# GpSimd waits for each edge column's two gathers to land, and the edge batches are split 21, 46 and 17 over three stages

## The chip, the cores and the metric

The kernel runs on one core of one Trainium2 chip. The metric is device time in microseconds (us) of one execution, here the median of several. TensorE (PE) multiplies matrices, VectorE (DVE) and ScalarE (ACT) work elementwise, GpSimd (POOL) issues the indirect DMAs, SyncE (SP) issues the plain ones. A profile is one execution recorded by the hardware; its times run from its first instruction.

## The reference

A network of two layers over a graph of 1250 nodes with 1024 features. The change lies in the graph attention of layer 0. Cut to that:

```
edge_index = jnp.stack([src, dst])                # 21250 edges
loop = jnp.arange(n); src = concat([src, loop]); dst = concat([dst, loop])
xl = (x @ Wl).reshape(n, H, D)                    # H = 4 heads of 64
xr = (x @ Wr).reshape(n, H, D)
msg = xl[src] + xr[dst]
act = jnp.where(msg > 0, msg, NEG_SLOPE * msg)
e = jnp.einsum('ehd,hd->eh', act, att)            # one score per edge and head
m = jax.ops.segment_max(e, dst); p = jnp.exp(e - m[dst])
out = segment_sum(p / segment_sum(p)[dst] * xl[src], dst) @ W_up
x = x + out + linear_attention(xn)
```

After it come a mixture of experts, a second graph layer with a second linear attention, and a second mixture of experts.

## The kernel before, in words

The program is a row of phases, and every phase ends with a barrier of all engines: the next one starts when the last engine and the last awaited DMA of the one before are done. Each engine has its own instruction stream, written in Python in program order, and executes it in order; a `wait_ge` in a stream holds back all that stands behind it in that stream.

The 21250 edges lie on 128 partitions in 168 **columns** of 128 edges. Two columns are a **batch**, so there are 84 batches. For each column GpSimd issues two gathers (`gather`, L520 to L525): 128 rows of 260 numbers of `xl`, picked by the source node, into `gl`, and 128 rows of `xr`, picked by the target node, into `gr`. For each batch VectorE computes the scores in four instructions (`step`, L579 to L592) after a wait on the semaphore of that batch's gathers, `s_g[slot]`. Then GpSimd scatters each column's scores, 128 times 4 numbers, to the matrix `scores` in device memory (`scatter`, L527 to L532); each scatter waits for the landing of the one before it. The buffers are a ring of `RING` = 6 batches, and GpSimd gathers `AHEAD` = 5 batches ahead of the batch that its loop has reached. Each DMA adds 16 to its semaphore when it has landed, so a column's pair adds 32.

These batches are spread over three stages, whose main work has nothing to do with them:

- the **counting stage** (`count_phase`), which builds the adjacency counts with matmuls of one-hot tiles while SyncE is still filling `scores` with a constant. GpSimd first issues 5 batches of gathers, then runs its loop over batches 0 to `COUNT_BATCHES` - 1 = 23. The first 8 iterations gather only. Before the first scatter come 10 small direct DMAs for the diagonal.
- the **attention stage** (`mix_phase`), linear attention in 8 slabs of 128 columns. GpSimd's loop runs over 48 batches. VectorE does an edge step at six places of each slab, `EDGE_AFTER`. In the first seven iterations after the counting stage GpSimd scatters two batches each, so that its scatters catch up from 8 batches behind the gathers' loop to one (`written`, L543).
- the **output stage** (`output_phase`), the attention's output product, with the last 12 batches. VectorE has 18 places for edge steps there. After the last scatter GpSimd waits until all have landed.

The loop in `gpsimd` (L547 to L569) issues, for each column of an iteration, the two gathers of the batch that lies 5 ahead and then one scatter.

Of the kernel before, what the change touches and what calls it, by code (L numbers as in the profile page):

```python
# [16 lines left out]
D = 1024  # L17
# [272 lines left out]
HD = HID // HEADS  # L290
# [3 lines left out]
EB = 2  # L294
BATCHES = -(-EDGE_COLS // EB) + 1
ET = EB * BATCHES
RING = 6
AHEAD = 5
LAG = 8
COUNT_BATCHES = 24  # L300
E_N = 8
EARLY = CHUNKS[2][0] // R
DEEP = 3
ROWS = 4
TREE_END = 80
SLAB_BATCHES = 6
MIX_END = COUNT_BATCHES + SLAB_BATCHES * (D // (2 * HD))
PAIRS = EDGES // (2 * R)
KH = HID // P
XW = HD + 2  # L310
# [158 lines left out]
class Edges:  # L469
# [50 lines left out]
    def gather(self, pool, b, j):  # L520
# [3 lines left out]
        for row, (buf, x) in enumerate(((self.gl, self.xl), (self.gr, self.xr))):  # L524
            pool.indirect_dma_start(buf[:, slot, j, :], None, x, self.at(row, EB * b + j)).then_inc(self.s_g[slot], 16)  # L525

    def scatter(self, pool, b, j):  # L527
        if j == 0:
            pool.wait_ge(self.s_e, b + 1)
        k = EB * b + j  # L530
        pool.wait_ge(self.s_sc, 16 * (T + 1) + 16 * k)
        pool.indirect_dma_start(self.scores, self.at(2, k), self.e[:, k, :], None).then_inc(self.s_sc, 16)  # L532
# [10 lines left out]
    def written(self, b):  # L543

        return max(0, b + 1 - max(1, LAG - max(0, b - COUNT_BATCHES)))

    def gpsimd(self, pool, first, end):  # L547
        if first == 0:
            pool.wait_ge(self.s_cell, 1)
            for b in range(AHEAD):  # L550
                for j in range(EB):
                    self.gather(pool, b, j)
        for b in range(first, end):
            done = range(self.written(b - 1) if b else 0, self.written(b))
            if 0 in done:
                self.diagonal(pool)
            for j in range(EB):
                if b + AHEAD < BATCHES:
                    self.gather(pool, b + AHEAD, j)
                for d in done[:1]:  # L560
                    self.scatter(pool, d, j)
            for d in done[1:]:
                for j in range(EB):
                    self.scatter(pool, d, j)
        if end == BATCHES:
            for d in range(self.written(end - 1), end):
                for j in range(EB):
                    self.scatter(pool, d, j)
            pool.wait_ge(self.s_sc, 16 * (T + 1) + 16 * ET)  # L569
# [145 lines left out]
def count_phase(nc, ident, at, deg_inv, heavy, counts, edges):  # L715
    spans, node, local, ends, nil, pm = counts.spans, counts.node, counts.local, counts.ends, counts.nil, counts.pm
    TURN = HOTS_DEEP
    with Phase(nc, "count") as ph:
# [14 lines left out]
        with nc.Block() as block:  # L733
            @block.sync
            def _(sp):
                counts.fill.issue(sp, len(counts.fill.left))
                for t in range(T):
                    sp.wait_ge(s_sb, t + 1)
                    move_rows(sp, at[t], a_tr, s_st)
                sp.wait_ge(s_st, LANDED * T)  # L740

            @block.gpsimd
            def _(pool):
                edges.gpsimd(pool, 0, COUNT_BATCHES)

            @block.vector
            def _(dve):
# [4 lines left out]
                for t in range(T):  # L752
                    lo, num, base = spans(dve, t)
                    with dve.Fori(0, num) as i:
                        for j in range(TURN):
# [3 lines left out]
                                              ALU.is_equal).then_inc(s_hot, 1)  # L759
                    while todo.u < COUNT_BATCHES * (t + 1) // T:  # L760
                        todo.step()
# [558 lines left out]
EDGE_AFTER = (("q", 0), ("kv", 1), ("kv", 4), ("kv", 7), ("q", 1), ("q", 2))  # L1320
# [4 lines left out]
def mix_phase(nc, name, act_hi, act_lo, wq, wk, wv, biases, sum_eps, flip, ident, mixt, output, edges=None):  # L1325
# [8 lines left out]
    flat = [(-1, "w", c) for c in W_ORDER]  # L1334
# [12 lines left out]
    with Phase(nc, name) as ph:  # L1347
# [60 lines left out]
        with nc.Block() as block:  # L1408
# [45 lines left out]
            def _(pool):  # L1454
# [3 lines left out]
                if edges is not None:  # L1458
                    edges.gpsimd(pool, COUNT_BATCHES, MIX_END)

            @block.vector
            def _(dve):
# [5 lines left out]
                def start(g, kind, j):  # L1468
                    if kind == "kv" and has_y:
                        U = unit(g, kind, j)  # L1470
                        if j == 0:
                            dve.wait_ge(s_bias, 32 * g + 32)
                        dve.wait_ge(s_kv, T * g + j + 1)
                        room(U)
                        dve.tensor_tensor(y[0:R, U % 3, 0:2 * PAIR], bank[bank_of((g, kind, j))][0:R, 0:2 * PAIR],
                                          bias_kv[:, :], ALU.add).then_inc(s_y, 1)
# [39 lines left out]
                def finish(g, kind, j):  # L1516
                    if kind in ("kv", "q"):
                        U, (p, n) = unit(g, kind, j), width(kind, j)
                        dve.wait_ge(s_hi, U + 1)
                        if kind == "q":  # L1520
                            o = CHUNKS[j][0]
                            dve.tensor_tensor(q[1][:, o:o + n], y[:, U % 3, 0:n], q[0][:, o:o + n].bitcast(F32),
                                              ALU.subtract).then_inc(s_lo, 1)
                        elif has_y:
                            dve.tensor_tensor(kv[1][:, j, 0:n], y[0:R, U % 3, 0:n], kv[0][:, j, 0:n].bitcast(F32),
                                              ALU.subtract).then_inc(s_lo, 1)
                        else:
                            dve.tensor_tensor(kv[1][:, j, 0:PAIR], y[0:R, U % 3, 0:PAIR],
                                              kv[0][:, j, 0:PAIR].bitcast(F32), ALU.subtract)
                            dve.tensor_tensor(kv[1][:, j, PAIR:n], bank[bank_of((g, kind, j))][0:R, PAIR:n],  # L1530
                                              kv[0][:, j, PAIR:n].bitcast(F32), ALU.subtract).then_inc(s_lo, 1)
                    elif kind == "n" and g < SLABS - 1:
                        o, n = CHUNKS[j]
                        dve.wait_ge(s_rec, NC * g + j + 1)
                        dve.tensor_tensor(num[:, o:o + n], bank[bank_of((g, "n", j))][:, 0:n], num[:, o:o + n], ALU.mult) \  # L1535
                           .then_inc(s_num, 1)
                    elif kind == "pair":
                        dve.wait_ge(s_shi, g + 1)
                        dve.tensor_tensor(sums[1][:, :], sums_f[:, :], sums[0][:, :].bitcast(F32), ALU.subtract) \
                           .then_inc(s_slo, 1)  # L1540
# [9 lines left out]
                dve.wait_ge(s_zero, 1)  # L1550
                todo = edges.turns(dve, COUNT_BATCHES) if edges is not None else None
                for i in range(len(flat) + 2):
                    if i < len(flat):
                        start(*flat[i])
                    first = 2 <= i and flat[i - 2][1] == "pair"
                    if first:
                        finish(*flat[i - 2])
                    if 1 <= i <= len(flat):
                        middle(*flat[i - 1])
                    if i >= 2 and not first:  # L1560
                        finish(*flat[i - 2])
                    if todo is not None and i < len(flat) and flat[i][1:] in EDGE_AFTER:
                        todo.step()

            @block.scalar
# [216 lines left out]
def output_phase(nc, name, act_hi, act_lo, mixt, output, ident, resid, dst, edges=None, turn=None, load=None):  # L1782
# [10 lines left out]
    with Phase(nc, name) as ph:  # L1793
# [33 lines left out]
        with nc.Block() as block:  # L1827
# [43 lines left out]
            def _(pool):  # L1871
                pool.memset(nil[:, :], 0.0).then_inc(s_nil, 1)
                if edges is not None:
                    edges.gpsimd(pool, MIX_END, BATCHES)

            @block.vector
            def _(dve):
                def split(g, c):
                    dve.wait_ge(s_whi, WC * g + c + 1)
                    whole, (hi, lo) = chunk(c, g % 2)  # L1880
                    dve.tensor_tensor(lo, whole, hi.bitcast(F32), ALU.subtract).then_inc(s_wlo, 1)
# [8 lines left out]
                for c in range(WC):  # L1890
                    split(0, c)
                todo = edges.turns(dve, MIX_END) if edges is not None else None
                for _ in range(2):
# [221 lines left out]
def before_steps(ph, nc):  # L2115
# [25 lines left out]
    def tensor(pe, out, mask):  # L2141
# [4 lines left out]
        return ins  # L2146

    return ones, gpsimd, vector, ready, tensor


# [8 lines left out]
def pick_steps(ph, nc, prob, s_prob, most):  # L2159
# [47 lines left out]
    def vector(dve):  # L2207
# [29 lines left out]
        dve.wait_ge(s_picked, 1)  # L2237

    return picked, b_tensor, gpsimd, tensor, vector


# [1255 lines left out]
```

## Time and profile before

| What | Value |
|---|---|
| median of 3 runs | 3112.68 us (3111.89 to 3115.27) |
| the profiled execution's own time | 3115.25 us |
| span of its trace | 3113.6 us |
| mean granted TensorE clock | 0.911 of full speed |
| TensorE busy | 2670.2 us, 86% of the span |
| VectorE busy | 1624.4 us, 52% |
| ScalarE busy | 947.8 us, 30% |
| GpSimd busy | 806.2 us, 26% |

The busy shares are means over stages that have different limits. Which engine ends a stage is read from the timeline at the end of that stage: the instruction after which only the barrier follows.

### The profile page before, as it was taken

Reading aid. Unit: us, or ns where it says so; the run is one execution under the profiler, and the core shown is the slowest. Engines: PE = TensorE matmul, PEld = TensorE weight load, DVE = VectorE, ACT = ScalarE, POOL = GpSimd, SP = SyncE. Lnnn points to the kernel's source line nnn. Section 1 sums busy time; section 2 is a strip of 40 time slices with the busy share of each in tenths; the row PEclk is TensorE's granted clock in tenths of the full one; section 3 lists DMA queues with packets and bytes.
Section 4 is the critical chain, followed back from the end, with each engine's and each line's share of the span. In section 5 each row is a group of like instructions: output and inputs, shape, how many; then the busy total and the mean of one; then the engine's idle time right before and its main releaser. Section 6 shows DMA issues by size and latency. Waiting matters only on the chain. (4 is left out here: it accounts for less than half of the span.)

```text
span 3113.6 us, 51737 instructions
## 1 busy us (share of the span) xinstructions
PE 2670.2 (86%) x19258; PEld 2519.8 (81%) x19258; DVE 1624.4 (52%) x3227; ACT 947.8 (30%) x1933; POOL 806.2 (26%) x790
## 2 busy tenths in 40 slices
PE   3877599999694988599968999899999989998278
PEld 3755499999694887488858999899998989998267
DVE  7377477777643875655535222254546232227455
ACT  4266433333202553054412000143434020011043
POOL 0177657777640332122110000000000000001244
PEclk6889799999896997599979999999999999999589
DMA  9683423333547971277654111111104551124173
GB/s 212 148 214 91 119 70 112 104 119 98 156 135 176 225 202 53 73 213 200 177 118 117 45 43 31 51 55 32 58 29 122 160 159 60 59 77 131 28 266 123
DMA packets 221773, 362.95 MB, mean 117 GB/s; under 512 B 38358, under 2 KB 164950, under 8 KB 220299
## 3 DMA queue, kind: packets, MB, share of 16 engines
q1 hardware_dynamic: 185117, 278.93, 32.3%
q0 software_dynamic: 36432, 80.98, 10.2%
q8 instruction: 148, 2.42, 0.3%
q14 instruction: 76, 0.62, 0.1%
HBM read 272.99 MB, written 98.18 MB: 119 GB/s over the span
## 5 line engine op out<-in xcount | busy, mean ns | idle before, releaser
L317 PE MATMUL mix_bank<-mix_wkv_hi,layer_act_hi 128*125 128x256 f32 x1280 | 360.7, 282 | 0.0
L318 PE MATMUL mix_bank<-mix_wkv_lo,layer_act_hi 128*125 128x256 f32 x1280 | 359.3, 281 | 0.0
L319 PE MATMUL mix_bank<-mix_wkv_hi,layer_act_lo 128*125 128x256 f32 x1280 | 359.0, 280 | 0.0
L317 PEld LDWEIGHTS mix_bank<-mix_wkv_hi,layer_act_hi 128*125 128x125 f32 x1280 | 237.7, 186 | 1.1 <-DVE sums_num L1535 0.3
L318 PEld LDWEIGHTS mix_bank<-mix_wkv_lo,layer_act_hi 128*125 128x125 f32 x1280 | 238.1, 186 | 0.2
L319 PEld LDWEIGHTS mix_bank<-mix_wkv_hi,layer_act_lo 128*125 128x125 f32 x1280 | 237.9, 186 | 0.0
L525 POOL DMA_INDIRECT edge_gl<-xl,edge_idx x168 | 174.8, 1040 | 197.4 <-POOLq L68 131.4
L532 POOL DMA_INDIRECT scores<-edge_e,edge_idx x168 | 179.5, 1069 | 138.4 <-DMA scores<-edge_e,edge_idx 92.4
L317 PE MATMUL out_bank<-out_w_hi,layer_act_hi 128*125 128x256 f32 x640 | 185.3, 289 | 9.4 <-DVE layer_act_lo L1900 7.2
L2977 PE MATMUL sage_pagg<-sage_z_hi,sage_cnt 125*125 125x256 f32 x800 | 192.7, 281 | 0.0
L2977 PE MATMUL sage_pagg<-sage_z_lo,sage_cnt 125*125 125x256 f32 x800 | 192.6, 281 | 0.0
L317 PE MATMUL sage_pz<-sage_wn_hi,layer_act_hi 128*125 128x256 f32 x640 | 182.5, 285 | 8.3 <-DVE sage_wn_lo L2789 7.6
L317 PE MATMUL sage_pown<-sage_ws_hi,layer_act_hi 128*125 128x256 f32 x640 | 181.0, 283 | 4.9 <-DVE sage_ws_lo L2789 4.9
L525 POOL DMA_INDIRECT edge_gr<-xr,edge_idx x168 | 168.5, 1003 | 51.2 <-issue 50.9
L318 PE MATMUL out_bank<-out_w_lo,layer_act_hi 128*125 128x256 f32 x640 | 181.6, 284 | 0.0
L319 PE MATMUL out_bank<-out_w_hi,layer_act_lo 128*125 128x256 f32 x640 | 181.3, 283 | 0.0
L318 PE MATMUL sage_pz<-sage_wn_lo,layer_act_hi 128*125 128x256 f32 x640 | 181.2, 283 | 0.0
L319 PE MATMUL sage_pz<-sage_wn_hi,layer_act_lo 128*125 128x256 f32 x640 | 180.8, 283 | 0.0
L318 PE MATMUL sage_pown<-sage_ws_lo,layer_act_hi 128*125 128x256 f32 x640 | 180.1, 281 | 0.0
L319 PE MATMUL sage_pown<-sage_ws_hi,layer_act_lo 128*125 128x256 f32 x640 | 180.0, 281 | 0.0
L844 PE MATMUL count_pa<-count_hot_s,count_hot_d 125*125 125x416 bf16 (+1 forms) x624 | 132.7, 373 | 28.9 <-DVE count_hot_s L758 24.1
L317 PE MATMUL mix_bank<-layer_act_hi,mix_wq_hi 128*128 128x416 f32 (+1 forms) x384 | 138.1, 360 | 13.8 <-DVE mix_wq_lo L1495 13.8
(554 smaller groups left out, 7519.3 us busy)
## 6 DMA issues: line engine op xcount, KB each, us to landing
ffn_raw<-in_L_ffn_w_dram SPq DMA_DIRECT2D x16, 2048.0 KB, 12.6
scores<-targets_hole SPq DMA_DIRECT2D x40, 546.9 KB
gat_sc<-scores SPq DMA_DIRECT2D x10, 2187.5 KB
ffn_raw<-in_L_ffn_W_dram SPq DMA_DIRECT2D x16, 1024.0 KB, 7.3
mix_raw<-in_L_mix_w_qkv_dram SPq DMA_DIRECT2D x24, 512.0 KB
sage_cnt<-at SPq DMA_DIRECT2D x20, 546.9 KB
layer_slab<-in_L_gnn_W_neigh_dram SPq DMA_DIRECT2D x8, 1024.0 KB, 5.7
layer_slab<-in_L_gnn_W_self_dram SPq DMA_DIRECT2D x8, 1024.0 KB, 5.5
```

The costliest lines, as they stand in the source:

```text
L317: pe.matmul(out, lhs[0], rhs[0], start=first, stop=False)
L318: pe.matmul(out, lhs[0], rhs[1], start=False, stop=False)
L319: return pe.matmul(out, lhs[1], rhs[0], start=False, stop=last)
L525: pool.indirect_dma_start(buf[:, slot, j, :], None, x, self.at(row, EB * b + j)).then_inc(self.s_g[slot], 16)
L532: pool.indirect_dma_start(self.scores, self.at(2, k), self.e[:, k, :], None).then_inc(self.s_sc, 16)
L844: ins = pe.matmul(pa[:, c, 0:n], hot_d[:, j, :], hot_s[:, j, o:o + n], start=False, stop=False)
L2977: ins = pe.matmul(pagg[u % 2][:, 0:SLAB], cnt[:, t, k, :], z[s][:, k, :], start=(k, s) == (0, 0), stop=(k, s) == (T - 1, 1))
```

## The change

A new method `landed` waits until both gathers of a column have landed; GpSimd calls it after each column's pair, in the prologue and in the loop. The numbers of batches per stage become 21, 46 and 17, and a guard ends VectorE's steps in the attention stage after 46.

```
-COUNT_BATCHES = 24
+COUNT_BATCHES = 21
-SLAB_BATCHES = 6
-MIX_END = COUNT_BATCHES + SLAB_BATCHES * (D // (2 * HD))
+MIX_END = COUNT_BATCHES + 46

+    def landed(self, pool, b, j):
+        pool.wait_ge(self.s_g[b % RING], 32 * EB * (b // RING) + 32 * (j + 1))

             for b in range(AHEAD):
                 for j in range(EB):
                     self.gather(pool, b, j)
+                    self.landed(pool, b, j)
...
                 if b + AHEAD < BATCHES:
                     self.gather(pool, b + AHEAD, j)
+                    self.landed(pool, b + AHEAD, j)
                 for d in done[:1]:
                     self.scatter(pool, d, j)
...
-                    if todo is not None and i < len(flat) and flat[i][1:] in EDGE_AFTER:
+                    if todo is not None and i < len(flat) and flat[i][1:] in EDGE_AFTER and todo.u < MIX_END:
                         todo.step()
```

How the instructions stand in their streams, with what each waits for in brackets (line numbers of the changed kernel differ by a few). First GpSimd, the prologue in the counting stage; `edge_gl` and `edge_gr` are the gathers' buffers, `edge_g0` the semaphore of ring slot 0. Before:

```order
L525 DMA edge_gl<-xl,edge_idx 128x260 [waits edge_cell]
L525 DMA edge_gr<-xr,edge_idx 128x260
L525 DMA edge_gl<-xl,edge_idx 128x260
L525 DMA edge_gr<-xr,edge_idx 128x260
L525 DMA edge_gl<-xl,edge_idx 128x260
L525 DMA edge_gr<-xr,edge_idx 128x260
```

With the change:

```order
L524 DMA edge_gl<-xl,edge_idx 128x260 [waits edge_cell]
L524 DMA edge_gr<-xr,edge_idx 128x260
L524 DMA edge_gl<-xl,edge_idx 128x260 [waits edge_g0]
L524 DMA edge_gr<-xr,edge_idx 128x260
L524 DMA edge_gl<-xl,edge_idx 128x260 [waits edge_g0]
L524 DMA edge_gr<-xr,edge_idx 128x260
```

The order is the same; from the second column on, the first gather of a column waits for the landing of the column before.

Second, GpSimd in the attention stage, an iteration that scatters two batches (`edge_sc` counts landed scatters, `edge_e` scored batches). Before:

```order
L525 DMA edge_gl<-xl,edge_idx 128x260 [waits edge_e]
L525 DMA edge_gr<-xr,edge_idx 128x260
L532 DMA scores<-edge_e,edge_idx 1562500x4 [waits edge_sc,edge_e]
L525 DMA edge_gl<-xl,edge_idx 128x260
L525 DMA edge_gr<-xr,edge_idx 128x260
L532 DMA scores<-edge_e,edge_idx 1562500x4 [waits edge_sc]
L532 DMA scores<-edge_e,edge_idx 1562500x4 [waits edge_sc,edge_e]
L532 DMA scores<-edge_e,edge_idx 1562500x4 [waits edge_sc]
```

With the change, the first such iteration:

```order
L524 DMA edge_gl<-xl,edge_idx 128x260 [waits edge_e]
L524 DMA edge_gr<-xr,edge_idx 128x260
L535 DMA scores<-edge_e,edge_idx 1562500x4 [waits edge_sc,edge_e,edge_g3]
L524 DMA edge_gl<-xl,edge_idx 128x260
L524 DMA edge_gr<-xr,edge_idx 128x260
L535 DMA scores<-edge_e,edge_idx 1562500x4 [waits edge_sc,edge_g3]
L535 DMA scores<-edge_e,edge_idx 1562500x4 [waits edge_sc,edge_e]
L535 DMA scores<-edge_e,edge_idx 1562500x4 [waits edge_sc]
```

Here the wait for the gathers stands at the scatter behind them.

Third, VectorE in the last slab of the attention stage. Before, the last two edge steps of that slab stand there (L587 to L591):

```order
L587 TENSOR_TENSOR edge_gl<-edge_gl,edge_gr 128x520 [waits edge_g4]
L588 SCALAR_TENSOR_TENSOR edge_gl<-edge_gl,edge_attb 128x2x256 [waits edge_link]
L590 TENSOR_REDUCE edge_e<-edge_gl 128x8 [waits edge_link]
L591 TENSOR_TENSOR edge_e<-edge_e,edge_gl 128x8 [waits edge_link]
L1490 SCALAR_TENSOR_TENSOR sums_y<-mix_bank,mix_bias_more,mix_ex 128x416 [waits const_zero,targets_span]
L1525 TENSOR_TENSOR mix_kv_lo<-sums_y,mix_kv_hi 125x256 [waits targets_nil]
L587 TENSOR_TENSOR edge_gl<-edge_gl,edge_gr 128x520 [waits edge_g5]
L588 SCALAR_TENSOR_TENSOR edge_gl<-edge_gl,edge_attb 128x2x256 [waits edge_link]
L590 TENSOR_REDUCE edge_e<-edge_gl 128x8 [waits edge_link]
L591 TENSOR_TENSOR edge_e<-edge_e,edge_gl 128x8 [waits edge_link]
L1490 SCALAR_TENSOR_TENSOR sums_y<-mix_bank,mix_bias_more,mix_ex 128x416 [waits const_zero,targets_span]
```

With the change the same stretch has none, and the two steps are done in the output stage:

```order
L1495 SCALAR_TENSOR_TENSOR sums_y<-sums_y,mix_ex 125x128 [waits targets_span]
L1530 TENSOR_TENSOR mix_kv_lo<-sums_y,mix_kv_hi 125x256 [waits targets_nil]
L1495 SCALAR_TENSOR_TENSOR sums_y<-mix_bank,mix_bias_more,mix_ex 128x416 [waits const_zero,targets_span]
L1530 TENSOR_TENSOR mix_kv_lo<-sums_y,mix_kv_hi 125x256 [waits targets_nil]
L1495 SCALAR_TENSOR_TENSOR sums_y<-mix_bank,mix_bias_more,mix_ex 128x416 [waits const_zero,targets_span]
L1527 TENSOR_TENSOR mix_q_lo<-sums_y,mix_q_hi 128x416 [waits targets_nil]
```

The attention stage's last two places for steps stay empty; its GpSimd loop has two iterations fewer, the counting stage's three fewer, the output stage's five more.

## Rows read from the trace of the kernel before

**Rows 1.** Page, costliest groups: GpSimd gathers and scatters, count, busy, mean ns.
```profile
L525 POOL DMA_INDIRECT edge_gl<-xl,edge_idx x168 | 174.8, 1040 | 197.4 <-POOLq L68 131.4
...
L532 POOL DMA_INDIRECT scores<-edge_e,edge_idx x168 | 179.5, 1069 | 138.4 <-DMA scores<-edge_e,edge_idx 92.4
...
L525 POOL DMA_INDIRECT edge_gr<-xr,edge_idx x168 | 168.5, 1003 | 51.2 <-issue 50.9
```

**Rows 2.** GpSimd timeline, counting: start, duration, instruction, [idle before it, releaser].
```profile
137.80 1.14 POOL L525 DMA_INDIRECT edge_gl<-xl,edge_idx  x1 [131.43 <-POOLq L68]
...
212.14 5.58 POOL L540 DMA_DIRECT2D scores<-layer_loops  x10
...
219.51 1.23 POOL L525 DMA_INDIRECT edge_gl<-xl,edge_idx  x1 [1.29 <-DVE edge_e L591]
...
360.42 1.00 POOL L532 DMA_INDIRECT scores<-edge_e,edge_idx  x1 [0.30 <-issue]
...
368.68 0.20 POOL L1455 MEMSET mix_one<- 125x128 f32 x1 [7.26 <-POOLq L68]
```

**Rows 3.** GpSimd timeline, attention and start of output.
```profile
393.15 0.99 POOL L532 DMA_INDIRECT scores<-edge_e,edge_idx  x1 [1.91 <-DMA scores<-edge_e,edge_idx]
...
395.53 0.97 POOL L532 DMA_INDIRECT scores<-edge_e,edge_idx  x1 [1.39 <-DMA scores<-edge_e,edge_idx]
...
509.70 0.97 POOL L525 DMA_INDIRECT edge_gl<-xl,edge_idx  x1 [0.30 <-issue]
510.97 0.95 POOL L525 DMA_INDIRECT edge_gr<-xr,edge_idx  x1 [0.31 <-issue]
512.23 1.00 POOL L532 DMA_INDIRECT scores<-edge_e,edge_idx  x1 [0.30 <-issue]
...
807.90 1.00 POOL L532 DMA_INDIRECT scores<-edge_e,edge_idx  x1 [0.30 <-issue]
...
813.82 0.52 POOL L1872 MEMSET out_nil<- 128x512 bf16 x1 [4.92 <-POOLq L68]
```

**Rows 4.** Windows: length, busy PE, PEld, DVE, ACT, POOL, clock, DMA, GB/s.
```profile
511.60:512.00 0.40, 0.40 (x6) 0.40 (x5) 0.30 (x1) 0.00 (x0) 0.32 (x1) 1.00 0.49 187
...
512.40:512.80 0.40, 0.40 (x6) 0.40 (x5) 0.40 (x2) 0.37 (x3) 0.40 (x1) 1.00 0.72 136
512.80:513.20 0.40, 0.40 (x6) 0.40 (x5) 0.40 (x1) 0.32 (x2) 0.40 (x1) 1.00 0.45 176
513.20:513.60 0.40, 0.40 (x5) 0.40 (x5) 0.36 (x2) 0.00 (x0) 0.10 (x2) 1.00 0.07 21
```

**Rows 5.** SyncE and VectorE timeline: last instruction of each stage.
```profile
343.68 5.86 SPq L38 DMA_DIRECT2D at<-count_a_tr  x4
...
795.57 0.59 DVE L1511 COPY sums_y<-mix_bank 128x416 f32<-128x416 f32 x1 [0.55 <-PE mix_bank L319]
...
950.50 0.83 SPq L38 DMA_DIRECT2D part<-out_res  x2
```

**Rows 6.** GpSimd timeline, output and start of the next stage.
```profile
904.85 0.97 POOL L532 DMA_INDIRECT scores<-edge_e,edge_idx  x1 [6.84 <-DMA scores<-edge_e,edge_idx]
...
934.36 0.97 POOL L532 DMA_INDIRECT scores<-edge_e,edge_idx  x1 [1.40 <-DMA scores<-edge_e,edge_idx]
...
956.22 0.17 POOL L1065 MEMSET gat_vals<- 125x80 f32 x1 [20.89 <-POOLq L68]
```

**Rows 7.** Longer stretches, the same columns.
```profile
150.00:190.00 40.00, 31.30 (x146) 21.65 (x144) 30.85 (x58) 25.26 (x76) 31.16 (x30) 0.83 1.08 276
650.00:700.00 50.00, 50.00 (x373) 49.62 (x372) 38.16 (x73) 18.19 (x47) 37.85 (x38) 1.00 0.39 115
960.00:1100.00 140.00, 100.90 (x694) 93.99 (x695) 97.28 (x162) 66.73 (x47) 33.68 (x26) 0.77 0.94 221
```

**Rows 8.** VectorE timeline, attention: the same edge step in two slabs.
```profile
600.96 0.69 DVE L587 TENSOR_TENSOR edge_gl<-edge_gl,edge_gr 128x520 f32<-128x520 f32 x1
...
652.97 0.69 DVE L587 TENSOR_TENSOR edge_gl<-edge_gl,edge_gr 128x520 f32<-128x520 f32 x1
```

## Prediction

> **What bounds the kernel now.** The profiled execution took 3115.25 us, 2.57 above the median of 3112.68; its span is 3113.6. A change under 0.2% (6.2 us) can't be told from none here. TensorE is busy 86% of the span, so the shares alone would put the bound there. I read the timeline at the end of each stage that handles edges instead, because a stage ends with its last engine.
>
> Counting: SyncE's last stores are issued by 349.54 [rows 5], but GpSimd's last scatter ends at 361.42, and the next stage starts 7.3 us after that [rows 2]. Attention: VectorE is done at 796.16 [rows 5], GpSimd at 808.90, 12.7 us later, and the next stage starts 4.9 us on [rows 3]. Output: here SyncE is last, at 951.33 [rows 5]. GpSimd ends at 935.33, and its next instruction starts 20.9 us later [rows 6]; had GpSimd been last, some 7.4 would have followed, so it has about 13.5 us to spare. GpSimd, busy 26% of the span, thus already ends two of the three stages. Whatever lengthens its stream lengthens them, with next to no cover.
>
> What is that stream? A column costs two gathers and a scatter, 1.04 + 1.00 + 1.07 us [rows 1], each after 0.30 us of idling [rows 3]: 4.01 us. As a test, 72 columns lie between the scatters at 512.23 and 807.90 [rows 3], 4.11 each.
>
> **The price of a wait.** The change adds 168 waits, one per column. Let W be the time from the end of a column's second gather to GpSimd's next instruction; it is 0.30 now. No gather is waited for on GpSimd before, so W is bounded.
>
> From below: a scatter that waits for the scatter just before it starts 1.39 us after that one's end [rows 3]. A scatter moves 2 KB, a gather 128 rows of 1040 bytes, 133 KB, so W is at least 1.4. From above: the scatter waited for at 393.15 was issued right behind a gather pair, 0.30 after it, took 1.00, and had landed 1.91 later [rows 3]: 3.2 us in which the pair and a scatter behind it got through. Between the ends I look at one column. Its second gather ends at 511.92 [rows 3]. The DMA share is 0.72 and 0.45 in the next stretches to 513.20 and only 0.07 after [rows 4], so the data itself flows for 1.3 us after the issue and most of its 133 KB moves in some 0.7 us, which the 2 KB of the scatter don't need. So 1.4 + 0.7 = 2.1, and I take **W = 2.2**, since other transfers share the engines in the attention stage (share 0.39 [rows 7]).
>
> The Trainium skill, "DMA: Bandwidth & Descriptors", section "Anatomy of one DMA — SWDGE (gpsimd) path", says that a DMA issued by GpSimd costs a fixed 2.0 us or so, mostly confirmation that the last byte has landed, plus its bytes at 436 GB/s. An estimate from that page is 2.3 us for a gather, and the sum below would be 17 us longer. The trace agrees in kind, but its 1.39 for a scatter lies below the page's fixed part.
>
> Busy stretches cost more. While SyncE fills `scores`, the DMA share is 1.08 at 276 GB/s [rows 7]; in the output stage one scatter's landing held GpSimd for 6.84 us [rows 6]. Between 2.2 and 6.8 I take 4.5 for the 10 columns of the prologue and for half of the output stage's 24.
>
> **The sum.** A column with its scatter now costs 4.01 - 0.30 + W = 5.91 us, one without a scatter 2.34 + W (1.04 + 0.30 + 1.00). Landing waits of scatters mostly vanish into W, as the pair is issued after the scatter that is waited for.
>
> Counting, 52 columns in place of 58, from 137.80 [rows 2]: prologue 10 x 6.84 = 68.4; 16 without scatter x 4.54 = 72.6; the diagonal's DMAs 7.4, as from 212.14 to 219.51 [rows 2]; 26 x 5.91 = 153.7. End at 439.9 instead of 361.4: **+78.5**. Six columns fewer are in that, some 24 us. Moving them alone would save only 9, as SyncE's stores then end the stage.
>
> Attention, 92 columns in place of 96: 92 x 5.91 = 543.7; 14 extra scatters of the catching up, which follow a scatter, 2.4 each [rows 3], 33.6; memsets 0.7. That is 578.0, against 440.2 from 368.68 [rows 2] to 808.90 [rows 3]: **+137.8**. What stands behind the wait is the scatter, the next gathers, and through them VectorE's steps: a slab takes 52.0 us now [rows 8], and 12 columns will take GpSimd 70.9. The lead of five batches, 5 x 52.0 / 6 = 43 us, is lost after two or three slabs; then VectorE stands at its edge step, TensorE runs out of freed banks behind it, and both follow GpSimd. TensorE's time is covered, since GpSimd still ends the stage.
>
> Output, 24 columns in place of 14: 24 x (3.71 + 3.35) = 169.4, with W the mean of 4.5 and 2.2; 12 scatters without gathers at 2.95 (ten steps from 904.85 to 934.36 [rows 6]), 35.4; memset 0.7. That is 205.5 against 121.5 from 813.82 [rows 3] to 935.33 [rows 6]: +84.0, less the 13.5 to spare: **+70.5**. The ten columns that moved here are what eats the spare time.
>
> The guard in VectorE's loop and the two empty places at the end of the attention stage cost and save nothing on the path: GpSimd ends that stage. The scores are the same, and the stages after the output stage read them unchanged.
>
> Sum: 78.5 + 137.8 + 70.5 = 286.8. From 3115.25 that gives 3402.1; less 2.57 for the median, **3399**.
>
> Bounds: W of 1.4 to 3.2 on 146 quiet columns is -117 to +146, and 2.2 to 6.8 on 22 busy ones -51 to +53, so 3232 to 3598 in all. For the forecast itself I hold W within 1.8 to 2.7 and the busy ones within half their bounds, since data still flows at 1.3 us: 3317 to 3498.
>
> **Rivals.** (1) A gather lands as fast as a scatter: W 1.4 to 1.8, and no more in the busy stretches. For it speaks that both go through the same queue; against it, rows 4. The sum is then 119 to 178: 3232 to 3291, at W = 1.6 some 3261.
>
> (2) TensorE becomes the bound because its clock falls. In the attention stage the clock is granted in full, 2.4 GHz, with TensorE busy throughout [rows 7]. With the change it has work for 52.0 of 70.9 us and waits in between. In the graph attention's last stage, where it waits often too, it was granted 0.77 [rows 7], a mix of 1.2 and 2.4 GHz; 52.0 / 0.77 = 67.5, still covered. Below 52.0 / 70.9 = 0.73 the clock decides: at 0.60 a slab takes 86.7, 15.8 more in each of 7.7 slabs, +121: 3520. Against it: a TensorE that is the bound has no gaps, and would be granted the full clock again. The Trainium skill, "TensorE: Matmul & The Clock Gate", section "HAM oscillation — how this bites in real kernels", describes this: waits for data between short bursts of matmuls put the array back to 1.2 GHz. By that rule the time is the 3520.
>
> (3) Landing is at its upper bound everywhere, W 3.2 and 6.8: 3500 to 3598.
>
> (4) Not slower: the wait is free, because a pair has landed by the time the next instruction could start. Then the counting stage ends 9 us earlier and the attention stage 12.7, at VectorE's 796.16. The output stage gets ten more columns, which the spare 13.5 and its own waits hide in part: 40 - 13.5 = 27 at worst. So -22 to +5, say 3104. The point is W: under about 0.5 us the waits cost nothing in sum. Against it stands 1.39 us for 2 KB [rows 3]. That the added wait were met at once, by increments of another column, is excluded by its count: it asks for exactly those of its own column, and the stream shows it ahead of the next gather.
>
> **How the numbers follow.** Forecast 0.73, (1) 0.10, (2) 0.08, (3) 0.07, (4) 0.02. The range 3260 to 3520 leaves out the lower half of (1), (4), most of (3) and the worse half of (2), under 0.2. Faster by over 0.2% is half of (4), 0.01; within 0.2% the other half, 0.01; slower 0.98.
>
> **What would show it.** GpSimd idles 1.9 to 2.5 us behind each second gather in the attention stage, with the gather's landing as releaser; a column there takes 5.9; the three stages end on GpSimd near 440, 1025 and 1236, and it is last in each; VectorE waits for gathers from the third slab on. Wrong if columns stay near 4.1, if VectorE or TensorE ends the attention stage, or if the granted clock in it is under 0.73.

## The result and the profile after the change

The changed kernel took 3427.94 us (median of 9 runs, 3423.86 to 3437.37), the kernel before 3112.29 (10 runs, 3105.71 to 3126.28). The ratio is 1.101, 95% interval 1.0991 to 1.103: 315.7 us slower, where 286.8 were forecast (3399). The profiled execution of the change took 3451.42 us, 23.5 above its median; stage lengths below are of that execution.

First the page's costliest groups, which answer to [rows 1]:

```profile
L535 POOL DMA_INDIRECT scores<-edge_e,edge_idx x168 | 186.2, 1109 | 414.1 <-DMA edge_gr<-xr,edge_idx 367.8
...
L524 POOL DMA_INDIRECT edge_gl<-xl,edge_idx x168 | 170.4, 1014 | 261.9 <-POOLq L68 130.7
...
L592 DVE TENSOR_TENSOR edge_gl<-edge_gl,edge_gr 128x520 f32<-128x520 f32 x84 | 58.6, 698 | 337.4 <-DMA edge_gr<-xr,edge_idx 337.1
```

The work is the same: 168 scatters of 1.1 us and, of the gathers, 168 of `xl` at 1.0. New is the idle time ahead of it. GpSimd idles 414.1 us in front of scatters instead of 138.4 [rows 1], and 367.8 of it ends when a gather lands. VectorE's first edge instruction waits for the same landings, 337.1 us in all.

Now GpSimd's timeline in the attention stage. It answers to the stretch from 509.70 in [rows 3], where each idle time was 0.30:

```profile
702.83 0.98 POOL L535 DMA_INDIRECT scores<-edge_e,edge_idx  x1 [2.12 <-DMA edge_gr<-xr,edge_idx]
...
708.44 1.32 POOL L535 DMA_INDIRECT scores<-edge_e,edge_idx  x1 [2.11 <-DMA edge_gr<-xr,edge_idx]
710.07 0.97 POOL L524 DMA_INDIRECT edge_gl<-xl,edge_idx  x1 [0.30 <-issue]
711.34 0.95 POOL L524 DMA_INDIRECT edge_gr<-xr,edge_idx  x1 [0.30 <-issue]
...
715.55 0.98 POOL L535 DMA_INDIRECT scores<-edge_e,edge_idx  x1 [3.26 <-DMA edge_gr<-xr,edge_idx]
...
721.15 1.32 POOL L535 DMA_INDIRECT scores<-edge_e,edge_idx  x1 [2.09 <-DMA edge_gr<-xr,edge_idx]
...
855.95 1.32 POOL L535 DMA_INDIRECT scores<-edge_e,edge_idx  x1 [2.12 <-DMA edge_gr<-xr,edge_idx]
```

W, the idle time from the end of a column's second gather to GpSimd's next instruction, stands in the brackets of the scatters: 2.1 us mostly, now and then more. From the scatter at 702.83 to that at 855.95 lie 25 columns, 6.12 us each (4.11 before, 5.91 forecast).

The ends of the stages, in the timelines of GpSimd, TensorE and VectorE; they answer to [rows 2, 3, 5, 6]:

```profile
449.82 0.98 POOL L535 DMA_INDIRECT scores<-edge_e,edge_idx  x1 [2.14 <-DMA edge_gr<-xr,edge_idx]
456.59 0.20 POOL L1460 MEMSET mix_one<- 125x128 f32 x1 [5.78 <-POOLq L68]
...
1063.34 0.98 POOL L535 DMA_INDIRECT scores<-edge_e,edge_idx  x1 [2.10 <-DMA edge_gr<-xr,edge_idx]
1068.26 0.52 POOL L1877 MEMSET out_nil<- 128x512 bf16 x1 [3.93 <-POOLq L68]
...
1274.09 0.97 POOL L535 DMA_INDIRECT scores<-edge_e,edge_idx  x1 [1.41 <-DMA scores<-edge_e,edge_idx]
1284.92 0.17 POOL L1070 MEMSET gat_vals<- 125x80 f32 x1 [9.87 <-POOLq L68]
...
1026.27 0.36 PE L318 MATMUL mix_bank<-mix_q_hi,mix_sums_lo 128*128 128x416 f32 x1
...
1242.43 1.41 DVE L1919 TENSOR_TENSOR out_res<-out_bank,out_res 125x256 f32<-125x256 f32 x4
```

GpSimd is last in all three stages, in attention 37.7 us behind TensorE, in output 31.2 behind VectorE and 30.4 behind the issue of SyncE's last store (1244.70). The stages take 319.5, 611.7 and 216.7 us instead of 230.9, 445.1 and 142.4. Those are 329.4 of the 336.2 by which the two profiled executions differ, so the loss lies in the three stages with the waits.

The prologue, GpSimd's timeline at its second, sixth, seventh, eighth and tenth column [rows 2 for its start before]; the bracket is the W of the column before:

```profile
146.74 1.19 POOL L524 DMA_INDIRECT edge_gl<-xl,edge_idx  x1 [7.25 <-DMA edge_gr<-xr,edge_idx]
...
187.04 1.13 POOL L524 DMA_INDIRECT edge_gl<-xl,edge_idx  x1 [8.27 <-DMA edge_gr<-xr,edge_idx]
...
194.75 1.29 POOL L524 DMA_INDIRECT edge_gl<-xl,edge_idx  x1 [5.33 <-DMA edge_gr<-xr,edge_idx]
...
199.39 0.94 POOL L524 DMA_INDIRECT edge_gl<-xl,edge_idx  x1 [2.10 <-DMA edge_gr<-xr,edge_idx]
...
209.15 1.09 POOL L524 DMA_INDIRECT edge_gl<-xl,edge_idx  x1 [2.12 <-DMA edge_gr<-xr,edge_idx]
```

Here W is 7 to 8 us five times, then 5.3, and then 2.1 to 2.9. SyncE's timeline has this beside it, the fill of `scores`, whose last DMA is issued at 186.10:

```profile
136.28 49.82 SPq L38 DMA_DIRECT2D scores<-targets_hole  x36
```

### The profile page after: what moved, and what is told of

Read it like the earlier page. It is cut to its first block and busy times, and to the rows that moved or that the text cites. A ratio compares the mean times of both kernels' runs of the same rounds, so it can differ in the third digit from the quotient of the medians.

```text
span 3449.6 us, 51816 instructions
## 1 busy us (share of the span) xinstructions
PE 2720.9 (79%) x19258; PEld 2563.3 (74%) x19258; DVE 1623.7 (47%) x3227; ACT 947.2 (27%) x1933; POOL 805.4 (23%) x790
## 5 line engine op out<-in xcount | busy, mean ns | idle before, releaser
L535 POOL DMA_INDIRECT scores<-edge_e,edge_idx x168 | 186.2, 1109 | 414.1 <-DMA edge_gr<-xr,edge_idx 367.8
L592 DVE TENSOR_TENSOR edge_gl<-edge_gl,edge_gr 128x520 f32<-128x520 f32 x84 | 58.6, 698 | 337.4 <-DMA edge_gr<-xr,edge_idx 337.1
```

What stands on the lines that cost most here:

```text
L592: link(dve.tensor_tensor(gl, gl, gr, ALU.add))
```

## The experiments

The theory: every landing that GpSimd is made to wait for, with nothing issued meanwhile, is paid in full, at 2.1 us in a quiet stretch and more beside bulk transfers. The rivals: the split makes the difference; the wait instruction itself costs; something of the start, not the fill, makes the prologue dear. Every diff is against the changed kernel. Stage lengths, from GpSimd's first instruction of a stage to its first of the next, are read from each kernel's timeline. E9's counting stage is read from 185.86 on, so GpSimd's standstill ahead of it is not in it:

| Kernel | waits on gathers | counting | attention | output | ratio to before |
|---|---|---|---|---|---|
| before | 0 | 230.9 | 445.1 | 142.4 | 1 |
| the change | 168 | 319.5 | 611.7 | 216.7 | 1.101 |
| E1 old split | 168 | 349.7 | 633.6 | 161.0 | 1.107 |
| E2 split, no waits | 0 | 217.9 | 430.2 | 167.6 | 1.0005 |
| E3 one wait a batch, late | 83 | 217.3 | 426.6 | 167.7 | 1.0005 |
| E4 one wait a batch, at once | 84 | 260.7 | 513.8 | 187.9 | 1.0455 |
| E5 attention's waits only | 92 | 220.4 | 607.0 | 165.0 | 1.0591 |
| E6 scatter ahead of the wait | 168 | 281.9 | 476.3 | 184.3 | 1.0414 |
| E7 wait behind every gather | 336 | 411.0 | 778.3 | 261.6 | 1.2018 |
| E8 interleaved scatters, split 22, 48, 14 | 0 | 223.5 | 430.1 | 144.4 | 0.9939 |
| E9 prologue after the fill | 168 | 287.0 | 611.2 | 216.5 | 1.1116 |
| E10 no waits in the prologue | 158 | 284.8 | 606.0 | 216.9 | 1.0954 |
| E11 split 22, 48, 14 | 0 | 224.2 | 450.8 | 142.1 | 0.9987 |
| E12 interleaved scatters, old split | 0 | 229.2 | 430.6 | 144.0 | 0.9964 |

**E1 and E2: the two halves of the change apart.** E1 keeps the waits and takes back the split:

```
-COUNT_BATCHES = 21
+COUNT_BATCHES = 24
-MIX_END = COUNT_BATCHES + 46
+MIX_END = COUNT_BATCHES + 48
```

> The waits with the split of before, 24, 48 and 12. Theory (exposed landing: 168 waits on GpSimd, each from the second gather's end to its landing, and GpSimd ends every stage): the number of waits is the same, so the time stays near that of the change, 3415 to 3440 us; the counting and attention stages get longer, by some 37 and 25 us, and the output stage shorter by as much. Rival (the split is what costs, the waits are hidden): near 3112 us.

Measured 3434.43 us, ratio 1.107 (1.1032 to 1.1109). Against the change, counting and attention are 30.2 and 21.9 us longer and output 55.7 shorter. E2 keeps the split and removes both calls of `landed`:

```
                     self.gather(pool, b, j)
-                    self.landed(pool, b, j)
...
                     self.gather(pool, b + AHEAD, j)
-                    self.landed(pool, b + AHEAD, j)
```

> The split 21, 46 and 17 without the waits. Theory: within -22 and +5 us of before, 3090 to 3118, as the counting stage ends with SyncE's stores 9 us earlier, the attention stage with VectorE 12.7 us earlier, and the output stage up to 27 us later. Rival (the split is what costs): near 3428 us.

Measured 3105.66 us, ratio 1.0005 (0.9986 to 1.0024). The split alone costs nothing that can be told in sum: counting and attention shrink by 13.0 and 14.9 us, output grows by 25.2. The waits alone cost all of it. Beside the waits the split saves some 0.6%, and by the two intervals, 1.0991 to 1.103 and 1.1032 to 1.1109, which just miss each other, anything from next to nothing to 1.2%.

**E3 and E4: is it the wait, or the landing?** Each wait is for a whole batch; E4 has 84, E3 has 83, as nothing waits for the last batch there. In E4 it stands right behind the batch's last pair:

```
-        pool.wait_ge(self.s_g[b % RING], 32 * EB * (b // RING) + 32 * (j + 1))
+        if j == EB - 1:
+            pool.wait_ge(self.s_g[b % RING], 32 * EB * (b // RING) + 32 * (j + 1))
```

In E3 it stands behind the next batch's first pair, a scatter and a pair later in the columns that have a scatter, and asks for the batch before:

```
-        pool.wait_ge(self.s_g[b % RING], 32 * EB * (b // RING) + 32 * (j + 1))
+        if j == 0 and b:
+            pool.wait_ge(self.s_g[(b - 1) % RING], 32 * EB * ((b - 1) // RING + 1))
```

> Split of the change; in place of the 168 waits one per batch, placed behind the first pair of the next batch, so that GpSimd waits for gathers that it issued some 4 us before (2.6 us in the prologue, where no scatter lies between). Theory (the exposed landing time costs, 2.5 us of it in quiet stretches): nearly nothing but some 5 us on each of the prologue's 4 waits; 3095 to 3140 us. Rival (a semaphore wait between indirect DMAs costs by itself, by breaking up GpSimd's pipeline): half of the change's loss, 3260 to 3290 us.

> Split of the change; GpSimd waits once per batch for both columns' gathers, right behind them, so 84 waits in place of 168. Theory: each wait exposes the landing of the last gather alone, so about half of the loss, 3250 to 3300 us. With the run before, which has as many waits, it tells the place of a wait from their number: theory 130 us and more between the two, rival (a wait costs by itself) none.

E3: 3104.26 us, ratio 1.0005 (0.9985 to 1.0025). E4: 3246.76, 1.0455 (1.0413 to 1.0497). Their number differs by one, their times by 142.5 us. GpSimd's waits say why. E3, then E4, with total us, times and the longest:

```profile
POOL edge_gl L524 <- DMA edge_gr<-xr,edge_idx: 28.5, 6, 5.2
```

```profile
POOL scores L536 <- DMA edge_gr<-xr,edge_idx: 182.8, 71, 7.8
...
POOL edge_gl L524 <- DMA edge_gr<-xr,edge_idx: 47.0, 12, 7.5
```

In E4 83 of the 84 idle here, (182.8 + 47.0) / 83 = 2.8 us each. In E3 77 of the 83 find the rows landed. The other six idle 28.5 us, all in the counting stage, and still that stage is no longer than in E2 (217.3 and 217.9 us). GpSimd's waits in E2's counting stage show what they replace, a wait for VectorE to free a buffer:

```profile
POOL edge_gl L524 <- DVE edge_e L594: 28.0, 8, 14.6
```

In E3 this wait is 0.3 us. So an exposed landing is paid only as far as GpSimd would not have waited for something else.

**E5: one stage alone.** The prologue's call is removed, and the loop's is limited:

```
-                    self.landed(pool, b + AHEAD, j)
+                    if first == COUNT_BATCHES:
+                        self.landed(pool, b + AHEAD, j)
```

> Waits in the attention stage alone (92 columns); counting and output stage as without waits, split 21, 46 and 17. Theory (each exposed landing is paid on GpSimd's stream, stage by stage): the split without waits was 3105.7 us; 92 columns at W = 2.5 instead of 0.30 add 202 us to GpSimd's stream there, of which some 13 may replace slack, so the attention stage goes from 430 to about 612 us (what it is with all waits), and the whole to about 3105.7 + 182 = 3288 us, ratio 1.055 to 1.063; counting stays near 218, output near 168. Rival (stages share the cost, a late ring from the prologue is what makes the attention stage long): without the prologue's waits the attention stage starts with a full ring and costs clearly less, under 580 us, ratio under 1.05.

Measured 3289.62 us, ratio 1.0591 (1.0543 to 1.0638). Attention takes 607.0 us, nearly what it takes with all waits, and the other two nearly what they take in E2. The stages add up, but not all of the waiting is new: the 92 waits idle 226.6 us, some 199 more than 0.30 each, and the stage is 176.8 us longer than in E2. GpSimd's waits for the landing of scatters and for VectorE's edge steps fell meanwhile, from 52.6 us in E2's stage to 24.4. A ring that the prologue left empty is not what makes attention long.

**E6: work under the wait.** The scatter goes between the pair and its wait:

```
                     self.gather(pool, b + AHEAD, j)
-                    self.landed(pool, b + AHEAD, j)
                 for d in done[:1]:
                     self.scatter(pool, d, j)
+                if b + AHEAD < BATCHES:
+                    self.landed(pool, b + AHEAD, j)
```

> The same 168 waits, but in the loop a column's scatter is issued between its two gathers and their wait. Theory (what costs is GpSimd's idle time until the landing): in the about 142 columns with a scatter, its 0.30 + 1.07 us now run while the gathers land, so W falls by 1.37 us in each, 195 us in all: 3428 - 195 = 3233 us, ratio 1.035 to 1.05; the prologue is as long as with the change, and the wait shows about 1.1 us in front of the next gather instead of 2.5 in front of the scatter. Rival (the wait instruction itself, or the landing, which a scatter in the same queue lengthens by as much as it hides): no gain, 3400 to 3440 us.

Measured 3231.29 us, ratio 1.0414 (1.0365 to 1.0464): the theory's 3233. GpSimd's timeline in attention:

```profile
650.77 0.95 POOL L524 DMA_INDIRECT edge_gr<-xr,edge_idx  x1 [0.31 <-issue]
652.03 0.99 POOL L535 DMA_INDIRECT scores<-edge_e,edge_idx  x1 [0.30 <-issue]
653.79 0.97 POOL L524 DMA_INDIRECT edge_gl<-xl,edge_idx  x1 [0.78 <-DMA edge_gr<-xr,edge_idx]
```

From the pair's end to the next gather it is 0.30 + 0.99 + 0.78 = 2.07 us, W again, with a scatter inside (2.03 and 2.11 in the columns beside it). The scatter does not lengthen the landing here; it hides 1.29 us of it. I had put the rest at 1.1; it is about 0.8 in these columns and 0.90 in the mean of the stage (68.5 us in 76 waits).

**E7: twice the waits.** `gather` waits behind its first row source too:

```
             pool.indirect_dma_start(buf[:, slot, j, :], None, x, self.at(row, EB * b + j)).then_inc(self.s_g[slot], 16)
+            if row == 0:
+                pool.wait_ge(self.s_g[slot], 32 * EB * (b // RING) + 32 * j + 16)
```

> 336 waits: also behind the first gather of each pair. Theory (each gather that is waited for pays its own landing, some 2.2 us in quiet stretches less the 0.30 of before, and more beside the fill): 168 x 2.0 = 336 us more than the change, and 10 first gathers of the prologue at up to 5 us instead of 2: 3760 to 3800 us, ratio 1.20 to 1.23. Rival (a landing's price comes mostly from the pair's bytes: one gather alone lands in half the time): W falls to about 1.4 for each gather, so the pair costs 2 x 1.1 = 2.2 more than before instead of 2.2: hardly above the change, 3430 to 3560 us, ratio 1.10 to 1.145.

Measured 3735.35 us, ratio 1.2018 (1.1964 to 1.2071): the ratio that the theory expected, the time 25 us under its range, the rival far off. The timeline in attention:

```profile
903.20 0.94 POOL L524 DMA_INDIRECT edge_gr<-xr,edge_idx  x1 [2.16 <-DMA edge_gl<-xl,edge_idx]
906.29 0.99 POOL L537 DMA_INDIRECT scores<-edge_e,edge_idx  x1 [2.15 <-DMA edge_gr<-xr,edge_idx]
```

A gather waited for by itself takes 2.16 us to land here, about the same as the second of a pair (2.11 in the change). W is the price of one landing, not of a pair's bytes.

**E9 and E10: the prologue.** E9 holds the prologue back until the fill has landed:

```
             pool.wait_ge(self.s_cell, 1)
+            pool.wait_ge(self.fill.s_fill, self.fill.count)
             for b in range(AHEAD):
```

> The change, and GpSimd starts its prologue only when SyncE's fill of scores has landed, near 190 us instead of 137. Theory (the prologue's landings of 7 to 8 us are the fill's doing, since they fall to 2.1 to 2.9 when SyncE's last fill DMA is issued): all ten prologue columns now idle 1.9 to 3 us behind their second gather; 26 columns without scatters at 4.6 us end near 310 us, where with the change they end near 287: about 23 us longer than the change, 3450 us, ratio 1.100 to 1.115. Rival (landings are long there because these are the first gathers of the program, or because of what the other engines do): 7 us stay, the ten columns take 97 us from 190 on, about 74 us longer than the change, 3500 us, ratio 1.12 to 1.13.

Measured 3452.52 us, ratio 1.1116 (1.1075 to 1.1157), inside the theory's range and outside the rival's. The same ten columns, in GpSimd's timeline:

```profile
185.86 1.14 POOL L524 DMA_INDIRECT edge_gl<-xl,edge_idx  x1 [179.46 <-DMA scores<-targets_hole]
...
190.35 0.94 POOL L524 DMA_INDIRECT edge_gl<-xl,edge_idx  x1 [2.07 <-DMA edge_gr<-xr,edge_idx]
...
226.31 1.00 POOL L524 DMA_INDIRECT edge_gl<-xl,edge_idx  x1 [2.53 <-DMA edge_gr<-xr,edge_idx]
```

They land in 2.0 to 2.6 us from the first on, so it is not that they are first. E9 alone does not tell the fill from the other engines' work, as these do less there too: TensorE is busy for 3.9 us from 187 to 212. The change does tell them apart: from 212 to 240, behind its fill, TensorE is busy for 24.1 of 28 us, and the landings take 2.0 to 2.9. That leaves the fill as what makes them take 7 to 8 us. It also explains the 5.33 at 194.75: in E9 the fill's last DMA is issued by 177.12 and GpSimd, which waits for its landing, starts at 185.86, so in the change, too, the fill's last DMA can be taken to land some 8 us after its issue at 186.10. E9 is longer than the change all the same, since GpSimd stands still for some 50 us.

E10 drops the prologue's ten waits and keeps the other 158:

```
             for b in range(AHEAD):
                 for j in range(EB):
                     self.gather(pool, b, j)
-                    self.landed(pool, b, j)
```

> The change without the ten waits of the prologue; the 158 of the loop stay. Theory (each exposed landing is paid, at the price of the stretch that it falls in): the prologue's 20 gathers end near 165 us as before the change, then two or three columns wait beside the fill at up to 10 us each, the other 13 or 14 take 4.6, so the columns without scatters end near 251 instead of 287: 36 us less than the change, 3392 us, ratio 1.082 to 1.096. Rival (the prologue is paced by the fill anyway, so its waits cost nothing): no difference from the change, ratio 1.098 to 1.106.

Measured 3396.86 us, ratio 1.0954 (1.0914 to 1.0995), at the upper end of the theory's range; its interval and the change's overlap by 0.0004, so the ratios alone hardly tell the gain. In the profile the 26 columns without a scatter take 120.2 us (128.05 to 248.29) instead of 155.3 (137.07 to 292.37): 35.1 less, 36 expected. The first three waits of the loop fall beside the fill and take 7.39, 7.99 and 7.40 us: the price goes with the stretch, not with the column.

**E8, E11 and E12: the same lesson on the kernel before.** It has exposed landings too: 14 scatters of the catching up, each behind the scatter just before it (1.39 us in [rows 3]). E8 has no waits on gathers, split 22, 48 and 14, and where two batches are scattered puts each scatter behind one gather (the lines of the split and of the two calls of `landed` are left out):

```
-    def gather(self, pool, b, j):
+    def gather(self, pool, b, j, between=()):
...
             pool.indirect_dma_start(buf[:, slot, j, :], None, x, self.at(row, EB * b + j)).then_inc(self.s_g[slot], 16)
+            for d, i in between[row:row + 1]:
+                self.scatter(pool, d, i)
...
+                if len(done) == 2 and b + AHEAD < BATCHES:
+                    self.gather(pool, b + AHEAD, j, [(done[j], 0), (done[j], 1)])
+                    continue
...
-            for d in done[1:]:
+            for d in done[1:] if b + AHEAD >= BATCHES else ():
```

> No wait for gathers; split 22, 48 and 14; in the seven iterations that scatter two batches, the four scatters stand behind one gather each, so that each scatter's landing runs beside a gather. Theory (an exposed landing, here that of a scatter behind a scatter at 1.39 us idle, is what a stage that GpSimd ends can save): 14 catch-up scatters lose about 1.1 us of idling each, so the attention stage, which GpSimd ended 12.7 us behind VectorE, is cut by 8 to 13 us; counting is cut by 4 to 9 us by its two batches fewer; output takes two batches more and grows by 0 to 5 us. In all 10 to 20 us less than before, ratio 0.993 to 0.997. Rival (the landing of a scatter is hidden behind the stage's other work anyway, or the gathers' buffers come late): no difference, ratio 0.998 to 1.002.

Measured 3086.52 us against 3109.27, ratio 0.9939 (0.9915 to 0.9962): faster than both kernels. E8's catching up in GpSimd's timeline:

```profile
386.84 0.97 POOL L524 DMA_INDIRECT edge_gr<-xr,edge_idx  x1 [0.30 <-issue]
388.12 0.99 POOL L537 DMA_INDIRECT scores<-edge_e,edge_idx  x1 [0.30 <-issue]
389.41 1.18 POOL L524 DMA_INDIRECT edge_gl<-xl,edge_idx  x1 [0.30 <-issue]
391.01 0.99 POOL L537 DMA_INDIRECT scores<-edge_e,edge_idx  x1 [0.43 <-issue]
```

Between two scatters lies a gather, and the landing that cost 1.39 us leaves 0.30 to 0.43 here. Of the 26 scatters from 367.70 to 445.00, 22 idle 0.30 to 0.87 us and four still 1.6 to 3.5. E11 is E8's split without the interleaving, E12 the interleaving with the old split (`COUNT_BATCHES` 24):

> No wait for gathers, split 22, 48 and 14, scatters where they were before. If the interleaved scatters made the gain of the run before, the attention stage is again ended by GpSimd near 445 us, counting takes about 223 and output 144: some 5 us under before, ratio 0.997 to 1.000. If the split made it, ratio 0.992 to 0.996 as in that run.

> No wait for gathers, the old split 24, 48 and 12, and in the catch-up iterations each scatter behind one gather. If the interleaving made the gain: the attention stage takes about 430 us instead of 445, counting and output stay at 231 and 142: about 15 us under before, ratio 0.993 to 0.997. If the split made it, no difference, 0.998 to 1.002.

E11: 3098.38 us, 0.9987 (0.9966 to 1.0007), no difference that can be told, attention at 450.8. E12: 3096.02 us, 0.9964 (0.9949 to 0.9978), attention at 430.6. The interleaving is what shortens attention. Whether the split adds to it stays open: the intervals of E8 and E12 overlap.

## Why the prediction was right, and where its terms were off

**What ends the stages** held: GpSimd ended two of three before, and all three with the change. That most of what is added to its stream is paid is what E5 shows for attention, where 92 waits make the ratio 0.0586 more than E2's, 182 us of 3109, or 1.98 each; all 168 make it 0.1005 more, some 313 us, 1.86 each. In output, where GpSimd had time to spare, its own stream grew by 85.3 us (121.5 to 206.8) and the stage by 74.3. One side step missed: with six columns fewer SyncE's stores were to end counting, 9 us earlier, but in E2 their issue ends at 336.26, GpSimd's last scatter at 343.41, and the stage is 13.0 us shorter.

**The price of a wait** was the term to be guessed. W = 2.2 was 1.4, a scatter's landing, plus 0.7 of data and a little for company. Measured are 2.1 us in quiet stretches; that the landing is made up of these two parts, no run shows. The reading of [rows 4] was off in one point: in the stretch left out there, 512.00 to 512.40, the DMA share is 0.01, so the data moves from about 0.5 to 1.3 us behind the issue and not for 1.3 us; the 0.7 stays. The mean in attention is higher. GpSimd's waits in that stage:

```profile
POOL scores L535 <- DMA edge_gr<-xr,edge_idx: 229.0, 92, 4.9
```

229.0 / 92 = 2.49. The stage took 607.7 us up to GpSimd's end where 578.0 were forecast, and 92 x (2.49 - 2.2) = 27 of the 29.7 too few are this mean. What was missed is how often another transfer lies on a landing. The 3.26 at 715.55 has a weight load beside it, in SyncE's timeline:

```profile
713.67 0.35 SPq L1422 DMA_DIRECT2D mix_raw<-in_L_mix_Wq_dram  x1
```

The slab behind it repeats this: 3.35 at 789.10, with the same load at 787.37. The DMA queues, read over each of the 92 waits, say it for the whole stage. In 54 of them only GpSimd's own queue moves packets, and these take 2.02 to 2.38 us. All 29 that take over 2.5 have company: in 22 of them SyncE's queue moves packets too, in the other 7 only queues that the profile calls instruction do, with a packet or two, as here in the wait that ends at 745.73 after 3.21 us (packets, MB, share of 16 engines):

```profile
q0 software_dynamic: 65, 0.14, 16.9%
q8 instruction: 1, 0.02, 2.0%
```

Company is not enough, though: 9 waits with it take no more than 2.38. E9 shows that company matters for the fill; for the rest it is read from the trace, not tried.

The Trainium skill, "DMA: Bandwidth & Descriptors", section "Anatomy of one DMA — SWDGE (gpsimd) path", puts the fixed part of such a DMA down mostly to the confirmation of the last byte. E7's 2.16 us for a gather by itself and 2.15 for the next one, also by itself, fit a price by the DMA, but no run here tells the confirmation from the data. The estimate from that page, 2.3, lies between the 2.16 from the end of the first gather's issue and the 3.13 from its start (900.07), and the measurement decides.

**Counting** ended 313.7 us after its start, forecast 302.1. The prologue took 76.6 instead of 68.4: W was 4.5 in the sum, but 7.2 to 8.3 while the fill was issued, 5.3 once at its end and 2.1 to 2.9 after it. The mean hid two prices. The 16 columns behind it took 78.7 instead of 72.6, the rest 158.4 instead of 161.1. **Output** took 206.8 to GpSimd's end, forecast 205.5; its mean W, guessed at 3.35, was 82.1 / 24 = 3.42, with 4.6 in the first twelve columns and 2.2 in the last twelve, as guessed. The 4.5 was a value between two bounds, and that a mean came out so near it is luck: the single waits of the first twelve go from 2.0 to 7.4. The longest, in GpSimd's timeline, and a load ahead of it in SyncE's:

```profile
1169.35 1.32 POOL L535 DMA_INDIRECT scores<-edge_e,edge_idx  x1 [7.41 <-DMA edge_gr<-xr,edge_idx]
...
1160.12 0.95 SPq L38 DMA_DIRECT2D out_res<-in_x_dram  x2
```

So the mis-sized terms are attention's W (27 us), the ten columns of the prologue (8) and the 16 behind it (6).

**What waits behind it**: VectorE was said to wait from the third slab on. Its first wait for a gather in attention is at the 11th edge step, at 556.64, so the lead of five batches was gone in the second slab, a slab sooner; that changed nothing, as GpSimd ended the stage.

**The rivals.** (1) A landing as short as a scatter's: no W is under 2.0 us in the rows of E9 or of the change. Its sum was too high in any case: the 22 busy columns stand in it at 2.2, and with 1.4 to 1.8 there too it is 102 to 169. (2) TensorE as the bound. Its clock from the attention stage's start to GpSimd's end, in the kernel before and in the change, and in two us of the change (length, busy PE, PEld, DVE, ACT, POOL, clock, DMA share, GB/s):

```profile
368.68:808.90 440.22, 420.34 (x3072) 414.74 (x3072) 313.37 (x617) 155.23 (x393) 306.53 (x305) 0.97 0.36 103
...
456.59:1064.32 607.73, 452.62 (x3072) 442.17 (x3072) 310.21 (x609) 154.37 (x393) 298.11 (x293) 0.86 0.26 73
...
719.10:721.10 2.00, 0.00 (x0) 0.00 (x0) 0.20 (x1) 0.00 (x0) 0.00 (x0) 0.50 0.26 73
```

The clock did fall, from 0.97 to 0.86 over the stage, and stood at 0.50, which is 1.2 GHz, within a pause from 713.64 to 724.21 without matmuls. This agrees with the Trainium skill, "TensorE: Matmul & The Clock Gate", section "HAM oscillation — how this bites in real kernels"; the 3520 us that hung on it did not come, as 0.86 is above the 0.73 at which the clock would decide, and TensorE was done 37.7 us ahead of GpSimd. (3) The upper bounds, 3.2 and 6.8 everywhere: the means were 2.49 in attention, 5.2 in the prologue and 4.6 in output's first half. The + 53 of that sum should be + 51 (22 x 2.3). (4) A wait that is free: not this one, but E3 is that rival made true, by asking a scatter and a pair later.

Not settled: why the profiled execution was 23.5 us above its median, and 6.8 of its 336.2 us that lie outside the three stages.

## What to carry to other kernels

On an engine that issues DMAs in order, price a wait by the idle time until its landing, less what the engine would have waited for anyway, and only where the engine ends its stage: some 84 waits cost 142 us right behind their gathers and nothing a scatter and a pair later. Where a wait has to stay, put independent issues between the DMA and the wait: a scatter there hid 1.29 of 2.07 us, and by the same means E12 became 0.4% faster than the kernel before, and E8, with another split, 0.6%. Price each stretch apart, by what else moves in it: the landing that took 2.1 us alone took 7 to 8 beside the fill.

## What the runs showed that I had not expected

A single gather of 133 KB lands in about the same time as the second of a pair, 2.16 us (E7) and 2.11 (the change), and a scatter issued behind the pair does not lengthen its landing (2.07, E6). The landing beside the fill, 7.2 to 8.3 us, is above the 6.8 that I had taken as the upper end of a busy stretch, and so is one landing in the output stage, 7.41 at 1169.35; E9's first landing after the fill takes 2.07. The fill's price was no use as a mean: the prologue's ten columns are five or six dear ones and four cheap ones.
